# A two-layer sequence model on one core: the last sequence's experts of layer 0 placed in the first two turns of layer 1's mixer

### What does this kernel compute?

```python
# layer 0: Mamba-2 style mixer, then 8 experts of rank 16, two per token
x = layernorm(x + mamba(x))
topw, sel = top_k(x @ Wg, 2)                   # weights by softmax of the two
cw = sum(one_hot(sel) * softmax(topw))         # (tokens, 8)
x = layernorm(x + einsum('ter,erd->td', einsum('td,edr->ter', x, A) * cw, B))
# layer 1: gated linear recurrence, then one of 8 experts (256 -> 1024 -> 256) per token
xn = clip(scale * x * rsqrt(mean(x * x) + 1e-6), -60000, 60000)
xc = silu(causal_conv4(xn) + conv_b)
dt, v, gate = split(xc @ in_proj_w)
dt = clip(softplus(dt + dt_bias), 0.001, 2.0)
y = chunked_scan(rope(v) * dt, -dt)            # chunks of 64 tokens
x = layernorm(x + ((y @ head_mix) * sigmoid(gate)) @ out_proj_w)
x = layernorm(x + routed_experts(x))
```

### What was edited?

Layer 0's block ends without the last turn; its steps are handed on to the mixer, where the steps "0a" to "2a" stand in turn 0 and "2b" to "4b" in turn 1. The rows' scales are made in two parts: sequences 0 to 5 ahead of layer 0's last recurrence, sequences 6 and 7 after the mixer's turn 1. The experts' buffers and weights are put in the part of the memory that the mixer keeps for layer 1's expert weights, and the load of these waits for the last rows of layer 0. Both blocks use the same eight banks of PSUM.

```diff
+class RowScales:
+        self.parts = [slice(0, (SEQS - 2) * TILES), slice((SEQS - 2) * TILES, NT)]
+    def mean_squares(self, dve, part):
+        at, n = self.parts[part], 4 * part
+        v, inv, ms = self.variance[:, at], self.inv[:, at], self.ms[:, at]
+        self.nc.vector.tensor_scalar(inv, v, LN_EPS, None, ALU.add).then_inc(self.made, 1)
+        dve.wait_ge(self.made, n + 1)
+        self.nc.vector.reciprocal(inv, inv).then_inc(self.made, 1)
+        dve.wait_ge(self.made, n + 2)
+        self.nc.vector.tensor_tensor(ms, inv, v, ALU.mult).then_inc(self.made, 1)
+        dve.wait_ge(self.made, n + 3)
+        self.nc.vector.tensor_scalar(ms, ms, RMS1_EPS, None, ALU.add).then_inc(self.made, 1)
+    def powers(self, pool, part):
+        at = self.parts[part]
+        pool.wait_ge(self.made, 4 * part + 4)
+        self.nc.gpsimd.tensor_tensor(self.inv[:, at], self.ms[:, at], self.minus_half[:, at], ALU.pow
+                                     ).then_inc(self.ready, 1)
...
     def slots(eng, front_stage, ssd_stage, experts_stage, ready_sequences=None):
...
+        if ready_sequences:
+            ready_sequences()
         in_turn(STEPS, ssd_stage(seq(SEQS - 1)), experts_stage(seq(SEQS - 2)))
-        in_turn(STEPS, experts_stage(seq(SEQS - 1)))
+        return experts_stage(seq(SEQS - 1))
...
+        def scales_of_done():
+            dve.wait_ge(x2_ready.sem, x2_ready.upto(Seq((SEQS - 3) // 2, (SEQS - 3) % 2)))
+            scales.mean_squares(dve, 0)
...
+    BESIDE = [["0a", "norm", "scan", "turn", "mix", "project", "0b", "1a", "carry", "convolve", "1b", "rotate", "out", "gate",
+               "end", "route", "2a"],
+              ["norm", "scan", "2b", "turn", "3a", "mix", "3b", "project", "carry", "convolve", "4a", "rotate", "out", "4b",
+               "gate", "end", "route"]]
...
-    def slots(eng, stages):
+    def slots(eng, stages, experts, after_experts=None):
...
-            in_turn(STEPS, *parts)
-
-        for n in range(min(lags), loop_from):
+            if n < len(BESIDE):
+                parts.append({step: experts[step] for step in experts if step in BESIDE[n]})
+                in_turn(BESIDE[n], *parts)
+            else:
+                in_turn(STEPS, *parts)
+
+        for n in range(loop_from):
             turn(n)
+            if n + 1 == len(BESIDE) and after_experts:
+                after_experts()
...
         sp.dma_start(tables, dram["tables"]).then_inc(ready, 16)
+        sp.wait_ge(x2_ready.sem, x2_ready.upto(layer0_done))
         load_experts(sp, dram, moe_weights, moe_loaded, range(EARLY))
...
                 if first(s, 0):
-                    act.wait_ge(rstd_ready, 1)
+                    act.wait_ge(scales.ready, 1)
+                if first(s, 5):
+                    act.wait_ge(scales.ready, 2)
+                    act.wait_ge(x2_ready.sem, x2_ready.upto(layer0_done))
...
-        pool.wait_ge(ms_made, 4)
-        nc.gpsimd.tensor_tensor(inv, ms, minus_half, ALU.pow).then_inc(rstd_ready, 1)
...
-        mean_squares()
-        slots(dve, [(3, output_stage), (2, scan_stage), (1, project_stage), (0, front_stage), (4, rout_stage)])
+        def scales_of_last():
+            dve.wait_ge(x2_ready.sem, x2_ready.upto(layer0_done))
+            scales.mean_squares(dve, 1)
+
+        slots(dve, [(3, output_stage), (2, scan_stage), (1, project_stage), (0, front_stage), (4, rout_stage)],
+              last_experts["dve"], scales_of_last)
```

More of the change, by code:

```diff
@@ L214, in first, with __init__, layer0 @@
     return isinstance(s.index, int) and s.index == n
-def layer0(nc, keep, ctx, dram, arena, split, consts, xres):
+class RowScales:
+    def __init__(self, nc, ctx, xres):
+        self.nc = nc
+        tensor = ctx.enter_context(nc.sbuf_tensor("row_scales", [P, 3 * NT], F32))
+        self.ms, self.inv, self.minus_half = (tensor[:, i * NT:(i + 1) * NT] for i in range(3))
+        self.variance = xres[:, :].rearrange("p (t r) -> p t r", r=ROW)[:, :, D]
+        self.made = ctx.enter_context(nc.semaphore("mean_squares_made"))
+        self.ready = ctx.enter_context(nc.semaphore("row_scales_ready"))
+        self.parts = [slice(0, (SEQS - 2) * TILES), slice((SEQS - 2) * TILES, NT)]
[14 more added lines that the diff above has]
+                                     ).then_inc(self.ready, 1)
+def layer0(nc, keep, ctx, dram, arena, split, consts, xres, bank, seg, scales):
     def sem(name):
@@ L233, in layer0 @@
     cut = Columns(arena, arena.shape[1])
+    w_a = cut.take(KD, ER)
+    w_g = cut.take(KD, E0)
+    w_b = cut.take(D)
+    spare = cut.take(1)
+    minus_half = cut.take(TILES)
+    u, x1 = cut.take(TILES, D), cut.take(TILES, D)
+    turned = cut.take(TILES * D)
+    x1_t = turned.rearrange("p (j k l) -> p j k l", k=KD, l=P)
+    v = turned.rearrange("p (j d) -> p j d", d=D)
+    gate = cut.take(8, TILES, E0)
+    g1 = cut.take(8, TILES)
+    hw = cut.take(TILES, ER)
+    hw_t = cut.take(TILES, P)
+    mv1 = cut.take(TILES, 2)
+    rstd1 = cut.take(TILES)
+    stats2 = cut.take(TILES, 6)
+    mv2 = cut.take(TILES, 2)
+    var2 = cut.take(TILES)
+    rstd2 = cut.take(TILES)
+    assert cut.at <= EARLY * EXPERT_COLS
     cut_split = Columns(split, split.shape[1])
@@ L243, in layer0 @@
     w_out = cut.take(INNER // P, D)
-    w_a = cut.take(KD, ER)
-    w_g = cut.take(KD, E0)
-    w_b = cut.take(D)
     w_dt = cut.take(KD, HEADS)
-    spare = cut.take(1)
     vec = cut.take(2 * KD + CONV_BLOCKS * (TAPS + 1) + INNER // P)
@@ L257, in layer0 @@
     a_neg = cut.take(HEADS)
-    minus_half = cut.take(TILES)
     rms_eps = cut.take(TILES)
     d_skip = cut.take(HEADS)
-    u, xhat = cut.take(TILES, D), cut.take(TILES, D)
+    xhat = cut.take(TILES, D)
     acc = xn_t = cut.take(KD, SEQ)
@@ L297, in layer0 @@
     stats1 = cut.take(TILES, 6)
-    mv1 = cut.take(TILES, 2)
     var1 = cut.take(TILES)
[L300 to L317, removed]
     seg_rows = seg[:, 0:TILES * P]
@@ L367, in layer0 @@
     var2_ready, rstd2_ready, x2_ready = count("var2_ready", 1), count("rstd2_ready", 1), count("x2_ready", 1, 1)
+    last_experts = {}
     block = ctx.enter_context(nc.Block())
@@ L372, in layer0, with slots @@
     STEPS = ["start"] + [f"{j}{part}" for j in range(TILES) for part in "ab"] + ["4a", "4b", "4c", "4d"]
-    def slots(eng, front_stage, ssd_stage, experts_stage):
+    def slots(eng, front_stage, ssd_stage, experts_stage, ready_sequences=None):
         def seq(n):
@@ L434, in front_stage @@
             return {"2b": move_c, "3b": place_rows}
-        slots(sp, front_stage, idle, idle)
+        last_experts["sp"] = slots(sp, front_stage, idle, idle)
     @block.gpsimd
@@ L447, in _ @@
         nc.gpsimd.memset(da, 0.0).then_inc(setup, 1)
-        pool.wait_ge(setup, 3)
+        nc.gpsimd.memset(scales.minus_half, -0.5).then_inc(setup, 1)
+        pool.wait_ge(setup, 4)
         def rsqrt(out, given, out_ready):
@@ L532, in experts_stage @@
             return {"4a": norm}
-        slots(pool, front_stage, ssd_stage, experts_stage)
+        def scales_of_done():
+            scales.powers(pool, 0)
+        last_experts["pool"] = slots(pool, front_stage, ssd_stage, experts_stage, scales_of_done)
     @block.scalar
@@ L674, in experts_stage @@
             return {"0b": lambda: x1_out(0), "1a": lambda: x1_out(1), "2a": second_best, "2b": hidden_out}
-        slots(act, front_stage, ssd_stage, experts_stage)
+        last_experts["act"] = slots(act, front_stage, ssd_stage, experts_stage)
     @block.vector
@@ L918, in experts_stage, with scales_of_done @@
                     "4a": variance, "4b": norm}
-        slots(dve, front_stage, ssd_stage, experts_stage)
+        def scales_of_done():
+            dve.wait_ge(x2_ready.sem, x2_ready.upto(Seq((SEQS - 3) // 2, (SEQS - 3) % 2)))
+            scales.mean_squares(dve, 0)
+        last_experts["dve"] = slots(dve, front_stage, ssd_stage, experts_stage, scales_of_done)
     @block.tensor
@@ L1147, in experts_stage, with layer1_mixer @@
                     "2a": lambda: project("h", w_a, ER), "2b": hidden_in, "3a": lambda: output(0), "3b": lambda: output(1)}
-        slots(pe, front_stage, ssd_stage, experts_stage)
-def layer1_mixer(nc, keep, ctx, dram, arena, consts, xres, blocks, moe_weights, moe_loaded, empty, slots_dram, filled):
+        last_experts["pe"] = slots(pe, front_stage, ssd_stage, experts_stage)
+    return last_experts, x2_ready
+def layer1_mixer(nc, keep, ctx, dram, arena, consts, xres, bank, scales, last_experts, x2_ready, blocks, moe_weights, moe_loaded,
+                 empty, slots_dram, filled):
     def sem(name):
@@ L1193, in layer1_mixer @@
     spare = cut.take(1)
-    ms = cut.take(NT)
-    inv = cut.take(NT)
+    inv = scales.inv
     clip_hi, clip_lo = cut.take(KD), cut.take(KD)
@@ L1237, in layer1_mixer @@
     ended, first_slot, expert = cut.take(BLOCKS, E1), cut.take(BLOCKS), cut.take(BLOCKS)
-    bank = [ctx.enter_context(nc.psum_tensor(f"l1_bank{i}", [P, 512], F32)) for i in range(8)]
```

(27 more changed lines are left out.)

### Where does the old version spend its time?

One profiled execution on the slowest core, in us unless ns is written; L12 is line 12 of the kernel. 1 busy time (PEld: TensorE's weight loads), 2 busy tenths in 40 slices (PEclk: granted clock), 3 DMA queues, 4 the chain that ended last, 5 costly groups with the idle time before them and its releaser, 6 DMA issues. The chain is left out here.

```text
span 1190.4 us, 17777 instructions
## 1 busy us (share of the span) xinstructions
PE 981.7 (82%) x5212; PEld 766.8 (64%) x5213; DVE 803.9 (68%) x1852; ACT 545.1 (46%) x775; POOL 525.8 (44%) x490
## 2 busy tenths in 40 slices
PE   2699889979897998996377988787538899999996
PEld 2466677757676776775233544455438899999996
DVE  4667786868788686874479899998424455545554
ACT  2455545454544555451165655554214344444441
POOL 2164536272634436272246677899511222222222
PEclk9899999989999999998578988887759999999999
DMA  7100000000000000000440000000146511111110
GB/s 240 24 1 15 1 16 1 15 1 6 8 5 11 0 15 0 15 1 0 144 145 1 0 1 18 18 18 23 45 140 203 174 34 35 35 35 34 35 35 5
DMA packets 31284, 46.17 MB, mean 39 GB/s; under 512 B 4925, under 2 KB 25022, under 8 KB 30976
## 3 DMA queue, kind: packets, MB, share of 16 engines
q1 hardware_dynamic: 21632, 31.48, 9.0%
q0 software_dynamic: 3408, 8.43, 1.9%
q10 hardware_dynamic: 6192, 5.68, 1.9%
HBM read 34.39 MB, written 11.05 MB: 38 GB/s over the span
## 5 line engine op out<-in xcount | busy, mean ns | idle before, releaser
L2081 PE MATMUL moe_hidden<-l_buffers,xres 128*128 128x128 f32 x1248 | 150.1, 280 | 0.5 <-ACT xres L2012 0.5
L2081 PEld LDWEIGHTS moe_hidden<-l_buffers,xres 128*128 128x128 f32 x1248 | 146.7, 197 | 0.9 <-ACT xres L2012 0.9
L2090 PE MATMUL moe_out<-l_buffers 128*128 x624 | 141.0, 379 | 0.0
L2090 PEld LDWEIGHTS moe_out<-l_buffers 128*128 128x128 f32 x624 | 115.6, 190 | 14.2
L1780 PE MATMUL l_bank<-l_buffers 128*128 128x512 f32 x192 | 102.1, 683 | 18.2 <-DVE l_buffers L1594 6.7
L2018 ACT ACTIVATE l_buffers<-l_buffers 128x1024 f32<-128x1024 f32 x39 | 41.2, 1057 | 159.4 <-DVE l_buffers L2036 159.4
L508 POOL TENSOR_TENSOR l_buffers<-l_buffers 128x512 f32<-128x512 f32 x32 | 76.8, 2401 | 81.2 <-DVE l_buffers L832 80.9
L1982 POOL TENSOR_TENSOR l_buffers<-l_buffers 128x1 f32<-128x1 f32 x39 | 22.2, 568 | 188.0 <-DVE l_buffers L2052 188.0
L742 DVE SCALAR_TENSOR_TENSOR l_buffers<-l_bank,l_buffers 128x511 f32<-128x511 f32 (+2 forms) x120 | 89.1, 748 | 20.6 <-ACT l_buffers L579 17.7
L1780 PEld LDWEIGHTS l_bank<-l_buffers 128*128 128x128 f32 x192 | 41.1, 222 | 67.7 <-issue 53.6
L2012 ACT COPY xres<-l_buffers 128x2048 f32 x39 | 73.8, 1891 | 18.3 <-issue 17.7
(11 more groups left out here) (271 smaller groups left out, 2321.3 us busy)
## 6 DMA issues: line engine op xcount, KB each, us to landing
l_buffers<-in_w SPq DMA_DIRECT2D x16, 1024.0 KB, 6.3
l_buffers<-slots ACTq DMA_DIRECT2D x39, 129.0 KB, 2.2
xres<-in_x SPq DMA_DIRECT2D x1, 3584.0 KB, 16.1
l_buffers<-in_w_in SPq DMA_DIRECT2D x1, 1160.0 KB, 8.4
l_buffers<-in_tables SPq DMA_DIRECT2D x1, 1032.0 KB, 6.5
l_buffers<-l_buffers SPq DMA_DIRECT2D x8, 128.0 KB, 2.2
l_split<-l_own_hi SPq DMA_DIRECT2D x8, 128.0 KB
l_split<-l_own_lo SPq DMA_DIRECT2D x8, 128.0 KB
```

Of the source, the lines that this page charges most:

```text
L2081: ins = mm(hidden_t[s.par][:, f * P:(f + 1) * P], w1_now[:, s.par, k * FF + f * P:k * FF + (f + 1) * P], x_t[:, s.par, k], start=(k == 0), ...
L2090: ins = mm(outs[s.par][:, 0:D], h_t[:, s.par, f], weights[:, bass.ds(e * EXPERT_COLS + (KD * FF + f * D), D)], start=(f == 0), stop=(f == ...
```

### How long did it take before?

| | |
|---|---|
| median of 3 runs | 1191.37 us (1190.42 to 1193.44) |
| profiled execution: its own time, its span | 1192.23 us, 1190.4 us |
| mean granted TensorE clock | 0.924 |
| PE busy | 981.7 us (82%) |
| DVE busy | 803.9 us (68%) |
| ACT busy | 545.1 us (46%) |
| POOL busy | 525.8 us (44%) |

### What was predicted before the run?

Bound by the last experts running alone and the mixer's wait for the power, then by steady DVE and POOL work. 30.8 - 8.8 - 6 - 1.5 = 14.5 us gained, so 1177 us, between 1169 and 1184.

### Faster or slower?

Change in run time: -0.51%.

The changed kernel takes 1186.57 us (median of 10 runs, 1177.79 to 1189.98) against 1192.11 us before (10 runs, 1188.49 to 1195.03). The ratio is 0.9949, with a 95% interval of 0.9924 to 0.9974: faster by 5.5 us, where the prediction's sum gave 14.5, and above its stated range of 1169 to 1184 us.

What follows compares the result with a forecast made beforehand.

Steps and rivals of the forecast that it cites:

- the earlier start: Mixer's first step: runs from about 557.4 us, after layer 0 closes and the channel parameters land, 30.8 us earlier.
- a power of 24 columns ahead of the last recurrence: Layer 0 on POOL: 24 of 32 columns, estimated at 4.1 us, stand before the last recurrence; 1.5 us charged.
- the two streams' order: Mixer's start: PE passes experts' work before the second sequence's transposes, at about 581.5 against 603.73 us; 22 us remain.
- the later rotation: Mixer, POOL: the small norm waits for DVE's variance ahead of the rotation, some 7 us later; about 6 us lost.
- the experts' chain and the wait for the power leave the path ahead of the mixer: Between layer 0 and mixer: the last sequence's experts and POOL's 5.43 us power no longer delay the mixer's start.
- what is gained reaches the end: Full mixer: bound by steady work on DVE and POOL, so a gain at its start should reach the end.
- layer 0 closes at 555.4 us: End of layer 0: it now closes at about 555.4 us, with the channel parameters 2.0 us after its close.
- The input weights that PE waits for: Mixer's start on PE: the input weights are waited for ahead of the experts' hidden part, itself about 17 us.
- The other side named: First power delays the last recurrence by 4.1 us and interleaved turns' handovers cost the whole 30.8 us: near 1195 us.

### Why the prediction had the direction right and the size wrong

The main cause of the measured outcome, 5.5 us gained where 14.5 were forecast: the change starts the mixer 23.3 us earlier (first row scaling at 564.88 against 588.20 us), and 12.1 us of that are given back in the mixer's third turn (from the third to the fourth row scaling), which grew from 20.4 to 32.5 us. The experts' variance and last normalisation were placed behind the convolution's taps. There they lie ahead of the first scan, and they push POOL's rotation (four products of 128x1024) out from beside the taps into the time of that normalisation and the last scales, where DVE and POOL shut each other out. With the variance and the normalisation moved ahead of the taps, and nothing else changed, that turn took 22.1 us and the kernel 1177.75 us instead of 1186.57. With only the rotation put back beside the taps the turn took 28.4 us, so that the rotation's place alone is some 4 us of the 12.1.

The forecast's sum was 30.8 us for the earlier start, less 1.5 for a power of 24 columns ahead of the last recurrence, less 8.8 for the two streams' order, less 6 for the later rotation. In the traces the start cost 6.0 us more than charged, the order 2.0 less, the rotation's turn 6.1 more, and the rest gave 1.3 back: 5.7 us are left of 14.5.

- **That the experts' chain and the wait for the power leave the path ahead of the mixer, and that what is gained reaches the end.** Right. The power over 32 tiles (5.43 us) and the last sequence's experts (a chain of 25.3 us) no longer stand ahead of the first row scaling, and the lead of 4.2 us at the fourth row scaling was one of 5.7 us at the end.
- **That layer 0 closes at 555.4 us, with 1.5 us charged for the power of 24 columns.** This term failed by its size: 562.99 us was measured. The power took 4.17 us, as estimated (4.1). It cost about 6.5 us: a wait of TensorE for POOL that put it 1.6 us back, and then 4.6 us more, because its granted clock fell to 0.50 and its matmuls took 3.67 and 3.78 us instead of 2.00 and 1.99 (some 0.3 us came later). With 20 of the 24 columns moved to a place where POOL was idle, the clock stayed at 1.00 and the kernel took 1180.52 us, 6.1 less. (A further 1.1 us of the late close was there before the changed part began.) The term looked at how long the work was and not at what a short wait does to the engine behind it. The Trainium skill, "TensorE: Matmul & The Clock Gate", section "Part 1: The HAM clock gate", says that an idle TensorE is put from 2.4 down to 1.2 GHz and gets the full clock back only after it has been busy again. The trace agrees, with 0.50 after the wait and 0.94 some ten microseconds later.
- **That the in-order engines cost 8.8 us up to the second transposes.** Nearly right: the lead fell from 23.32 to 16.56 us there, 6.8 us. The input weights that PE waits for were not a visible cost.
- **That the later rotation costs about 6 us.** This is the step that failed most, with 12.1 us measured for its turn. It found the delay of the rotation (it began 10.1 us after the start of the swap ahead of it instead of 1.4: some 9 us later by relative place, for the 7 forecast) but gave no price to what the rotation would then run beside: it took the other operations at their lengths undisturbed. From the end of the taps to the scan, 3.0 us became 14.8: the variance 1.9, the wait for POOL's norm 1.3, the normalisation 6.1 instead of 1.4, the scales 4.8 instead of 0.9. Exclusion is the cause of the last two: with POOL held back until DVE was through, the normalisation took 1.97 us and the scales' steps 0.17 to 0.20. It was not enough to undo it there, since that kernel took 1185.90 us, not told apart from 1186.57: the blocked time went to the scan. What helped was to run the rotation beside operations that it does not block, and to take the variance and the normalisation out of the way of the scan.
- **The other side named** was both streams holding each other up to 1195 us. It did not come about as named: in the two interleaved turns the lead fell by 7.0 us, to 16.3, not by 30.8, and the larger loss came one turn later, by exclusion and not by handovers. The 4.1 us of the first power, named there in full, were less than it cost.

The Trainium skill, "SBUF — State Buffer", section "Who interferes with whom", has the rule behind this: VectorE and GpSimd share one pair of ports as an exclusive lock that is held for the whole instruction, and VectorE needs it in its two-port modes, which copy and tensor_scalar can enter, or with two inputs in SBUF while GpSimd reads SBUF. The traces agree for these steps: tensor_scalar and tensor_tensor on 8 columns took 2.26 and 2.15 us beside GpSimd's products and 0.17 alone, while the taps, with one input in PSUM, took 4.53 us both with and without one.

What is left open: moving the last scales two turns on gained 6.6 us by the medians, though the turn that they left stayed at 32.0 us. The gain appears later, between the seventh and the eighth row scaling: 29.4 and 29.3 us in the two traces with the scales two turns on, 35.7 to 36.0 us in the five with them in the changed kernel's place. Part of it is lost again around that turn, and the whole stretch from the fourth row scaling to the experts takes 244.5 and 245.0 us against 247.9 to 249.9. Why the scales' place decides this turn is not shown.

### What carries over to other kernels?

Work moved into another stage's idle time is priced by what it will run beside, not by its length where it ran alone: for each VectorE step that reads only SBUF, see what GpSimd does at that moment, and lay GpSimd's large operations beside VectorE's reads from PSUM. Making one of the two wait for the other saved nothing here. And a few microseconds of GpSimd work ahead of a chain that feeds TensorE cost more than they last if TensorE runs dry and its clock falls: here 4.17 us of work, 6.5 us of time.

### What did the runs show of the hardware?

- A chain of small dependent steps is a bad partner for back-to-back GpSimd operations: a step on 8 columns can wait out nearly a whole product of 2.35 us, as those of 2.26 and 2.15 us did. The power on GpSimd is costly for its size: 1.0 us for 4 columns, 1.74 for 8, 4.17 for 24 and 5.43 for 32, where a product of 1024 columns takes 2.35.
- In the full turns it is a matter of tenths of a microsecond who gets in first. In the changed kernel, the timeline of DVE and of POOL near 732 us:

```profile
732.00 2.34 POOL L1435 TENSOR_TENSOR l_buffers<-l_buffers 128x1024 f32<-128x1024 f32 x1 [0.46 <-ACT l_buffers L1530]
732.04 2.33 DVE L1675 TENSOR_TENSOR l_buffers<-l_buffers 128x16 f32<-128x16 f32 x1
```

The same step with the last scales placed later, where POOL's product began at 733.06 us:

```profile
731.64 0.17 DVE L1675 TENSOR_TENSOR l_buffers<-l_buffers 128x16 f32<-128x16 f32 x1
```

By the next first tap the two traces lie 5.9 us apart (748.41 against 742.56 us) where they had been 0.4 apart before the step. This was not chance from trace to trace: the like step took 2.33 or 2.34 us in all five traces with the scales in the changed kernel's place, and 0.17 us in both with the scales later and in the kernel before. That such a step alone costs the whole difference is not shown, nor is it whether it makes the runs of one kernel scatter by more than 10 us (1177.79 to 1189.98 for the changed one).
